# Routed experts in tiles of 128 rows, with resident weights and DMA transposes, in place of tiles of 256

### What is the reference?

```python
shared = _swiglu(x, wg_s, wu_s, wd_s) * RATIO
affinity = jax.nn.sigmoid(jnp.einsum('bsh,eh->bse', x, centroids))
biased = affinity + gate_bias
_, top_idx = jax.lax.top_k(biased, K)                      # K = 2 of E = 16
top_aff = jnp.take_along_axis(affinity, top_idx, axis=-1)
weights = top_aff / (top_aff.sum(-1, keepdims=True) + EPS)
mask = (jax.nn.one_hot(top_idx, E, dtype=x.dtype) * weights[..., None]).sum(-2)
routed = jnp.zeros_like(x)
for e in range(E):                                         # wg, wu: 512 x 256, wd: 256 x 512
    routed = routed + mask[..., e:e + 1] * _swiglu(x, wg[e], wu[e], wd[e])
return shared + routed
```

### What was edited?

Tiles have 128 slots, and there are 47 of them. The token rows are the stationary operand in the gate and up products and the weights move, 512 columns at a time; the hidden rows come out untransposed. The input rows are transposed by DMA from DRAM, the hidden rows by DMA in SBUF, and a tile's down product comes four tiles after its gate and up product. Each of the 16 experts (a run of tiles) is fetched and split once, by GpSimd, into one of eight slots; the first is loaded during the shared stage and split by ScalarE and VectorE. TensorE reads each tile's run number from a register that packs four of them; routing computes these, each run's row in the weight table and the tile at which it ends. Unused tiles run with the last expert. Zeros for the slots are stored one tile of 128 at a time.

```diff
-SLOTS = 256
+SLOTS = P
+RUN_SLOTS = 8
+PACK = 4
...
 # routing: 4 VectorE steps go, some 20 small ones come, among them
+                done.mark(dve.tensor_scalar(any_tile[:, :], tiles[:, :], 1.0, None, ALU.min))
+                done.mark(dve.tensor_tensor_scan(runs_end[:, :], one_row[:, :], any_tile[:, :], 0.0, ALU.mult, ALU.add))
+                done.mark(dve.tensor_reduce(pack_f[:, :], owner[:, :].rearrange("p (q j) -> p q j", j=PACK), AX.X, ALU.add))
+                done.mark(dve.tensor_copy(plan["tile_pack"][:, :], pack_f[:, :]))
...
 # shared stage, GpSimd
+                row = pool.value_load(run_row[0:1, 0:1], min_val=0, max_val=(E_ROUTED - 1) * P)
+                pool.dma_start(w_first[:, :], w_table[bass.ds(row, P), :]).then_inc(first_loaded, 16)
...
 # routed stage, SyncE
+                def load(q, j):
+                    sp.dma_start_transpose(xT[j][:, :, :], slot_rows[bass.ds((DEEP * q + j) * SLOTS, SLOTS), :]
+                                           ).then_inc(x_loaded[j], 16)
+                def hidden(q, j):
+                    sp.wait_ge(y_ready, DEEP * q + j + 1)
+                    sp.wait_ge(lo_ready, DEEP * q + j + 1 + 2)
+                    sp.dma_start_transpose(hidT[j][:, :, :], hid_p[j][:, :]).then_inc(hidT_loaded[j], 16)
+                def turn_of(q, j):
+                    hidden(q - 1, j)
+                    sp.wait_ge(gate_up_done, DEEP * q + j + 1)
+                    load(q, j)
...
 # TensorE
+                def gate_up_of(q, j, pack):
+                    at = at_of(pack, j)
+                    pe.wait_ge(x_loaded[j], 16 * q + 16)
+                    pe.wait_ge(hid_ready, DEEP * q + j + 1)
+                    pe.wait_ge(dn_ready, run_of(pack, j) + 1)
+                    for k in range(KC):
+                        for a, b in ((0, 0), (0, 1), (1, 0)):
+                            ins = pe.matmul(gate_up[j % 2][:, :], xT[j][:, b * KC + k, :],
+                                            w[a][:, bass.ds(at + k * 2 * F_EXP, 2 * F_EXP)], ...
+                def down(q, j, pack):
+                    pe.wait_ge(hidT_loaded[j], 16 * q + 16)
+                    pe.wait_ge(y_copied, DEEP * q + j + 1)
+                    for f in range(FC):
+                        for a, b in ((0, 0), (1, 0), (0, 1)):
+                            ins = pe.matmul(py[j % 2][:, :], hidT[j][:, a * FC + f, :],
+                                            w[b][:, bass.ds(at + GU + f * C, C)], ...
+                with pe.Fori(1, FULL) as q:
+                    before, now = packed(q - 1), packed(q)
+                    for j in range(DEEP):
+                        down(q - 1, j, before)
+                        gate_up_of(q, j, now)
...
 # ScalarE, a tile: copy_out (PSUM to y, and its store) of four tiles ago, silu, hidden_high; VectorE: product, hidden_low
...
 # GpSimd
+                def split(run):
+                    pool.wait_ge(w_loaded[run % 2], 16 * ((run + 1) // 2))
+                    if run >= RUN_SLOTS:
+                        end = pool.value_load(run_end[0:1, run - RUN_SLOTS:run - RUN_SLOTS + 1], ...
+                        pool.wait_ge(y_ready, end + DEEP)
+                    pool.tensor_copy(w[0][:, gu_at], w_f[run % 2][:, 0:GU]).then_inc(gu_hi, 1)
+                    pool.tensor_tensor(w[1][:, gu_at], w_f[run % 2][:, 0:GU], w[0][:, gu_at], ALU.subtract
+                                       ).then_inc(gu_ready, 1)
+                    pool.tensor_copy(w[0][:, dn_at], w_f[run % 2][:, GU:]).then_inc(dn_hi, 1)
+                    pool.tensor_tensor(w[1][:, dn_at], w_f[run % 2][:, GU:], w[0][:, dn_at], ALU.subtract
+                                       ).then_inc(dn_ready, 1)
+                for run in range(1, E_ROUTED):
+                    split(run)
+                    if run + 2 < E_ROUTED:
+                        fetch(run + 2)
...
 # stage_kv
-    Z_TILES = 2
+    Z_TILES = 1
```

More of the change, by code:

```diff
@@ L527, in ln_transpose, with stage_route @@
     return vector, tensor, scalar, gpsimd, aff_ready
-SLOTS = 256
-SUB = SLOTS // P
+SLOTS = P
+RUN_SLOTS = 8
 TILES_R = (2 * TOK + E_ROUTED * (SLOTS - 1)) // SLOTS
+PACK = 4
+PACKS = (TILES_R + PACK - 1) // PACK
 W_ROW = KC * 2 * F_EXP + FC * C
 GU = KC * 2 * F_EXP
-def stage_route(nc, X, xnT, rows, share, slot, w_rows, ident, centroids, gate_bias, ff_part, scales, inv_w, gu, dn,
+def stage_route(nc, X, xnT, rows, share, slot, plan, ident, centroids, gate_bias, ff_part, scales, inv_w, gu, dn,
                 w_gate_up, w_down):
@@ L549, in stage_route @@
         wide = [P, NT, E_ROUTED]
+        square = [P, E_ROUTED, E_ROUTED]
+        assert square == wide
         cent = m.sb("cent", [P, KC, E_ROUTED], F32)
@@ L558, in stage_route @@
         tile_no = m.sb("tile_no", [P, TILES_R, E_ROUTED], F32)
-        row_no = m.sb("row_no", [P, TILES_R], F32)
+        run_no = m.sb("run_no", [P, E_ROUTED, E_ROUTED], F32)
+        any_tile = m.sb("any_tile", [P, E_ROUTED], F32)
+        runs_end = m.sb("runs_end", [P, E_ROUTED], F32)
+        run_f = [m.sb(f"run_f{i}", [P, E_ROUTED], F32) for i in range(2)]
+        last_run = m.sb("last_run", [P, 1], F32)
+        unused = m.sb("unused", [P, 1], F32)
+        at_last = m.sb("at_last", [P, E_ROUTED], F32)
+        power = m.sb("power", [P, PACKS * PACK], F32)
+        pack_f = m.sb("pack_f", [P, PACKS], F32)
         earlier = m.sb("earlier", [P, P], BF16)
@@ L649, in _ @@
                 dve.memset(one_row[:, :], 1.0).then_inc(step, 1)
+                dve.memset(owner[:, :], 0.0).then_inc(step, 1)
+                for j in range(PACK):
+                    dve.memset(power[:, :].rearrange("p (q j) -> p q j", j=PACK)[:, :, j:j + 1], float(E_ROUTED ** j)
+                               ).then_inc(step, 1)
                 vector(dve)
                 done = Steps(dve, step)
-                done.n = 2
+                done.n = 3 + PACK
                 dve.wait_ge(loaded, 32)
@@ new lines, in _ @@
+                done.mark(dve.tensor_scalar(unused[:, :], tiles_end[:, E_ROUTED - 1:], -1.0, float(TILES_R),
+                                            ALU.mult, ALU.add))
+                done.mark(dve.tensor_tensor(biased[:, :, :], run_no[:, :, :],
+                                            runs_end[:, :].unsqueeze(1).to_broadcast(square), ALU.is_equal))
+                done.wait()
+                done.mark(dve.tensor_scalar(owner[:, :], owner[:, :], last_run[:, 0:1], None, ALU.min))
+                done.mark(dve.tensor_tensor(biased[:, :, :], biased[:, :, :],
+                                            any_tile[:, :].unsqueeze(1).to_broadcast(square), ALU.mult))
@@ new lines, in _ @@
+                done.mark(dve.tensor_scalar(at_last[:, :], run_no[:, :, 0], runs_end[:, E_ROUTED - 1:], unused[:, 0:1],
+                                            ALU.is_equal, ALU.mult))
+                done.wait()
+                done.mark(dve.tensor_tensor(owner[:, :], owner[:, :], power[:, :], ALU.mult))
+                done.mark(dve.tensor_tensor(picked[0][:, :, :], biased[:, :, :], expert_no[:, :, :], ALU.mult))
+                done.mark(dve.tensor_tensor(picked[1][:, :, :], biased[:, :, :],
+                                            tiles_end[:, :].unsqueeze(1).to_broadcast(square), ALU.mult))
@@ new lines, in _ @@
+                done.wait()
+                done.mark(dve.tensor_reduce(pack_f[:, :], owner[:, :].rearrange("p (q j) -> p q j", j=PACK), AX.X, ALU.add))
+                for i in range(2):
+                    done.mark(dve.tensor_reduce(run_f[i][:, :], picked[i][:, :, :], AX.X, ALU.add))
+                done.wait()
+                done.mark(dve.tensor_copy(plan["tile_pack"][:, :], pack_f[:, :]))
+                done.mark(dve.tensor_scalar(plan["run_row"][:, :], run_f[0][:, :], float(P), None, ALU.mult))
@@ L735, in _ @@
+                done.mark(dve.tensor_tensor(run_f[1][:, :], run_f[1][:, :], at_last[:, :], ALU.add))
+                done.wait()
+                done.mark(dve.tensor_copy(plan["run_end"][:, :], run_f[1][:, :]))
                 dve.wait_ge(all_ready, 1)
@@ L750, in stage_norm, with stage_shared @@
             block.gpsimd(gpsimd)
-def stage_shared(nc, X, xnT, rows, slot, slot_rows, gu, dn, w_ff, w8_ff, inv_w):
+def stage_shared(nc, X, xnT, rows, slot, slot_rows, gu, dn, w_ff, w8_ff, inv_w, w_first, run_row, w_table):
     n_exp = 2
@@ L824, in _ @@
                 pool.wait_ge(scattered, 2 * NT * 16)
+                pool.wait_ge(first_loaded, 16)
             @block.tensor
@@ L925, in _, with stage_routed @@
                                                      ALU.mult, ALU.add).then_inc(y_added, 1)
-def stage_routed(nc, slot_rows, slot_out, w_rows, w_table):
-    assert TILES_R % 2 == 1
+def stage_routed(nc, slot_rows, slot_out, tile_pack, run_row, run_end, w_first, w_table):
+    DEEP = PACK
     with ExitStack() as stack:
         m = Names(nc, stack, "routed")
[L938 to L955, removed]
@@ new lines, in stage_routed @@
```

(200 more changed lines are left out.)

128 lines of the change are left out of this document (21 added, 107 removed).

### What did one profiled run look like?

The page is one execution under the profiler, slowest core; times in us unless marked ns, Lnnn a source line. Parts: engine busy times, 40 slices in busy tenths (PEclk is TensorE's granted clock), DMA queues, the critical chain, the costliest instruction groups (busy, mean ns, idle before and its releaser), DMA issues. The chain is left out here.

```text
span 1814.5 us, 35394 instructions
## 1 busy us (share of the span) xinstructions
PE 1482.0 (82%) x9974; PEld 874.6 (48%) x9974; DVE 1337.7 (74%) x2373; ACT 1066.0 (59%) x1917; POOL 738.2 (41%) x605
## 2 busy tenths in 40 slices
PE   5969773997799999414899999999999998706777
PEld 2534372443677777312455555555555555403322
DVE  6987657786677777672688778777877877486698
ACT  3756653322555555123777776777687777344685
POOL 1017775600555555465564346435543533022000
PEclk9769955999899999756899999999999999957988
DMA  4139711723677777442465555555655555300111
GB/s 168 48 116 351 261 70 42 283 93 117 240 286 280 285 288 271 142 115 76 82 129 122 104 99 122 127 99 101 139 111 101 103 104 105 70 41 0 46 47 46
DMA packets 338347, 246.36 MB, mean 136 GB/s; under 512 B 277745, under 2 KB 290033, under 8 KB 332658
## 3 DMA queue, kind: packets, MB, share of 16 engines
q1 hardware_dynamic: 319122, 155.56, 33.8%
q0 software_dynamic: 10736, 73.93, 10.7%
q10 hardware_dynamic: 8432, 16.25, 2.3%
HBM read 125.10 MB, written 53.48 MB: 98 GB/s over the span
## 5 line engine op out<-in xcount | busy, mean ns | idle before, releaser
L1842 ACT ACTIVATE att_prob<-att_s,att_low 128x512 f32<-128x512 f32 x256 | 184.3, 720 | 166.7 <-DVE att_low L1907 166.1
L1916 DVE SCALAR_TENSOR_TENSOR att_p<-att_prob,att_inv,att_p 128x512 bf16<-128x512 f32 x256 | 230.1, 899 | 5.7 <-ACT att_p L1849 1.8
L1907 DVE CUSTOM_DVE_ANT_0 att_s<-att_bank_s,att_nmask 128x512 f32<-128x512 f32 x256 | 175.5, 686 | 57.9 <-PE att_bank_s L1745 55.6
L1759 PE MATMUL att_bank_o<-att_pT,att_V_hi 128*128 128x128 bf16 x2048 | 200.9, 220 | 2.4 <-DMA att_pT<-att_p 2.4
L1759 PEld LDWEIGHTS att_bank_o<-att_pT,att_V_hi 128*128 (+1 forms) x2048 | 169.0, 98 | 62.6 <-DMA att_pT<-att_p 3.4
L1759 PE MATMUL att_bank_o<-att_pT,att_V_lo 128*128 128x128 bf16 x1024 | 186.6, 220 | 0.0
L1849 ACT ACTIVATE att_p<-att_prob,att_inv 128x512 bf16<-128x512 f32 x256 | 181.0, 707 | 0.4 <-DVE att_inv L1912 0.4
L1996 POOL TENSOR_TENSOR att_q_lo<-att_qf,att_q_hi 128x512 bf16<-128x512 f32 x64 | 74.5, 1165 | 255.8 <-ACT att_q_hi L1836 255.7
L1213 POOL TENSOR_TENSOR routed_w_lo<-routed_w_f,routed_w_hi 128x2048 bf16<-128x2048 f32 x31 | 126.3, 4074 | 20.8 <-ACT routed_w_hi L1075 19.9
L1156 DVE TENSOR_TENSOR routed_hid_lo<-routed_hid,routed_hid_hi 128x256 bf16<-128x256 f32 x62 | 99.6, 1607 | 29.5 <-ACT routed_hid_hi L1097 28.9
L1724 PE MATMUL att_bank_q<-xnT_hi,att_wq_hi 128*128 (+1 forms) x256 | 99.0, 387 | 18.8 <-POOL att_wq_lo L2033 18.7
(11 more groups left out here) (315 smaller groups left out, 4194.1 us busy)
## 6 DMA issues: line engine op xcount, KB each, us to landing
slot_rows<-kv_zeros SPq DMA_DIRECT2D x31, 512.0 KB, 7.5
routed_xr<-slot_rows SPq DMA_DIRECT2D x31, 512.0 KB, 4.0
slot_out<-routed_y ACTq DMA_DIRECT2D x31, 512.0 KB, 2.8
ff<-w_ff SPq DMA_DIRECT2D x16, 512.0 KB, 5.8
shared_ff<-w_ff SPq DMA_DIRECT2D x32, 256.0 KB, 3.8
X<-x SPq DMA_DIRECT2D x4, 1024.0 KB, 8.9
wkv_v<-ctx_t SPq DMA_DIRECT2D x16, 256.0 KB, 2.6
w_ff<-shared_ff SPq DMA_DIRECT2D x32, 128.0 KB, 1.7
```

Source lines behind the costliest of these rows:

```text
L1759: ins = pe.matmul(bank_o[h % 2][:, i * P:(i + 1) * P], V[a][:, it % 2 * TPB + k, :], pT[N % SLOTS_P][:, c * TPB + k, :], start=(k == 0 and ...
L1842: act.activation(prob[N % SLOTS_P][:, :], s[N % SLOTS_S][:, :], ACT.Exp, scale=-1.0, bias=low[:, N:N + 1], accum_out=total[:, N:N + 1]).th ...
L1907: dve.tensor_tensor_reduce(s[N % SLOTS_S][:, :], bank_s[N % 2][:, :], nmask[:, N % TPB, :], 1.0, 3.0e38, ALU.add, ALU.min, low[:, N:N + 1] ...
L1916: dve.scalar_tensor_tensor(p[N % SLOTS_P][:, 1, :], prob[N % SLOTS_P][:, :], inv[:, N:N + 1], p[N % SLOTS_P][:, 0, :], ALU.mult, ALU.subtr ...
```

### How long did it take before?

| | |
|---|---|
| median of 3 runs | 1815.74 us (1814.53 to 1816.74) |
| profiled execution, own time / span | 1816.24 us / 1814.5 us |
| routed stage, from ScalarE's table load to its last store's landing (about) | 444.0 to 751 us |
| first expert matmul in it | 462.75 us |
| first and last of 31 GpSimd weight subtractions | 456.8 and 732.4 us |
| first gather of the combination | 752.8 us |
| busy share of the span: TensorE / VectorE / ScalarE / GpSimd | 82% / 74% / 59% / 41% |

### What happened to the run time?

The kernel now needs 3.3% less time.

The changed kernel takes 1751.09 us (1750.56 to 1770.54, 4 runs) against 1815.68 us: ratio 0.967, 95% interval 0.9604 to 0.9737, 64.6 us less. Beside a later set of runs of the kernel before it took 1761.4 us (1754.09 to 1770.11), ratio 0.9711 (0.9679 to 0.9742). Its runs spread over 20 us; the 7 of the kernel before there lie within 1.5 us. The profiled execution took 1751.48 us, span 1749.1 us.

A forecast was written before the change was run, and what follows sets the result against it. TensorE sets the routed stage's pace (about 307 us); DMA engines would bound it next: 47 x 4.0 + 56 = 244 us, plus 16 is 260, 47 less; routing gives back about 5. Forecast 1772 us, range 1722 to 1834.

The forecast's parts named there:

- TensorE's work: Routed stage: a new tile is 18 matmuls of 512 columns at 0.215 us, 3.9 us; 182 us for 47 tiles.
- The transposes leaving TensorE: Routed stage: the transposes leave TensorE for DMA, one for a tile's inputs and one for its hidden rows; not sized separately.
- The DMA engines as the next limit: Routed stage: DMA is the tighter limit, 47 tiles x 4.0 us plus 56 us for the weights, 244 us.
- 0.68 us for the store: Routed stage: each tile's 256 KB store costs 0.68 us at the store queue's rate, within the DMA sum.
- start and drain: Routed stage: 16 us added to the 244 us of DMA work, making the stage 260 us, 47 less.
- GpSimd "close to TensorE, not above it": Routed stage: GpSimd splits each of 15 experts by itself, some 10.5 us with issue, 158 us in all.
- The start: Routed stage: its start loses most of the 18.7 us before its first expert matmul.
- Routing's longer VectorE chain: Routing: the longer chain of small VectorE steps gives back about 5 us.
- fewer zeros at nothing: Zeros stored for the slots: storing fewer of them was priced at nothing.
- The load in the shared stage: Shared stage: its extra load falls into GpSimd's 90 us of idleness.
- The slower side: Routed stage: input transposes go by bytes, DMA 276 us, TensorE loses its clock; stage about 325 us, kernel 1838; slower 0.25.

### Why was the prediction right in direction and range, and too small?

The kernel was 64.6 us faster; 43.7 were forecast (1772 us, range 1722 to 1834). The routed stage gave 79.9 us where 47 were forecast, and the stretches around it lost 14 where 5 were.

**The main cause is fewer padded slots, on the engine that sets the pace.** The routed stage was bound by TensorE (97% busy at full clock in mid-stage). Tiles of 128 need 47 x 128 = 6016 slots, tiles of 256 needed 31 x 256 = 7936; the products cost 72 TensorE columns a slot either way. With 59 tiles of 128, 7552 slots, the changed kernel took 1801.45 us instead of 1751.09: 4.2 us for each added tile, with TensorE busy 99% of the windows behind the last weight split, where these tiles run. The change saves 15 such tiles' worth of slots; at that price, an estimate, 63 us (58 at 0.215 us for 512 columns), about the whole gain, while the other terms come near to cancelling: a shorter start and transposes off TensorE on one side, waits, lost clock and the stretches around the stage on the other. What a tile costs while the DMA engines are full was not measured, and the kernel before was not tried with fewer tiles of 256. That the expert's weights are fetched and split once per expert is worth little by itself: with only two of 31 fetches and splits left in, the kernel before went from 1818.05 us, its median beside these runs, to 1803.15 us. It is a part of running small tiles, which would otherwise need 47 fetches; a kernel that fetches 47 times was not tried.

**TensorE's work: held.** Forecast were 182 us for 47 tiles, at 0.215 us for each of 18 matmuls. From first matmul to last copy the stage took 217.6 us: the 182, 24.7 us of waits, and a remainder of some 11 us, in which the reduced clock and the end of the pipeline fall.

**The transposes leaving TensorE: little net gain for the inputs.** They free about 20 us of TensorE, an estimate, but TensorE then waited 21.3 us for transposes by DMA. With the inputs' transposes put back on TensorE the changed kernel took 1752.53 us, and its DMA waits were 1.7 us; its routed stage was 6 to 8 us longer (237.1 against 230.6 and 228.9 us), and what made up for that was 5 us behind the stage, which no run explains. The hidden rows never needed a transpose in the kernel before; they need one now because the weights move.

**The DMA engines as the next limit: right kind, wrong size, and this is the step that failed.** The forecast priced the engines at 244 us, with 3.33 us of all engines for a tile's two transposes: it took attention's transposes, 1.33 us each, to be of 128x512, like the hidden rows' one, and put the inputs' one of 128x1024 at 2.0. Attention's are of 128x1024: its high and low halves lie side by side in the tile that one DMA transposes. In the changed kernel the two together took 2.05 us with no weights in flight (640 to 660 us: 5.1 pairs in 52.5% of 20 us), and 2.48 us with weights in flight (480 to 620 us: 29.7 pairs in 52.5% of 140 us). With 2.05 and the forecast's 0.68 us for the store the same sum is 47 x 2.73 + 56 = 184 us, near TensorE's 182, and with 16 us for start and drain a stage of 200 us, 107 less than before. The stage measured 228.9 us, 79.9 less. The 29 us between are what the sum had at nothing: TensorE waited 24.7 us, and beside the weights the transposes took longer. The likely reading is that two nearly equal limits do not overlap freely: the engines were full from 480 to 620 us (queue shares of 52.5, 40.6 and 17.8%), and input transposes, which land 3.4 us after issue without weights in flight, took 7.1 us. Without the input transposes the kernel took 1734.34 us and TensorE's DMA waits fell from 21.3 to 7.0 us.

That the forecast erred no more than it did, and on this side, is in part luck. With 2.05 us for the two transposes, and its own 5 us for routing, it would have been about 1714 us, 37 too low and below its range; with 2.48 us, 1734 us, 17 too low. The transposes' excess stood in for waits that the sum left out.

**GpSimd "close to TensorE, not above it": held.** Its 15 splits took 170 us (forecast 158), and with the input transposes left out the stage became 18 us shorter (210.6 us) behind the same splits. It is close, though: in a second profile of the changed kernel TensorE waited 3.9 us for splits.

**The start: held.** Table load to first expert matmul fell from 18.7 to 6.9 us.

**Routing's longer VectorE chain, and fewer zeros at nothing: held.** Forecast were 5 us, and the shared stage began 5.1 us later. The slot numbers, which routing has ready ahead of its new steps, were done at 307.3 us before and 307.6 after, so the new steps are what took the time, and storing fewer zeros gave nothing.

**The load in the shared stage "falls into GpSimd's idleness": wrong.** GpSimd had the time, the DMA engines did not: from 315 to 335 us of the kernel before their share was 0.90 to 0.99. Ahead of the scatters, the 1.5 MB delay the first pieces of the FP8 weights; ScalarE waits 2.7 and 3.1 us for them ahead of the activation that empties a bank of PSUM (where TensorE's results land) for TensorE, and the stage takes 138.0 us, 4.5 more than before. With the load behind the scatters it took 132.7 us.

**The slower side.** It put the stage at 325 us: 276 us of DMA work, with 2.67 us for an input transpose, and a lost clock on top. Neither came in that size: an input and a hidden transpose together took 2.05 to 2.48 us, and all that is lost between TensorE's 182 us and the 217.6 measured, beside its waits, is 11 us. The clock fell only behind gaps: in the longest, 6.95 us without a matmul that end at 485.98 us, the mean granted clock was 0.82 from 480 to 485 us and 0.50, the lower of the two levels, in the next 5 us; from 490 us it was whole again.

**Left open.** After the first gather the changed kernel lost 4.8 us, 4.0 of them behind attention's last transpose (254.1 against 250.1 us), in code that did not change. The granted clock in attention's last 16 us was 0.68 against 0.89, and 1.00 in the variant with TensorE transposes, which took 250.3 us there; why it differs was not tried. It is no chance of one profile: behind that last transpose all five profiles of the changed kernel and its variants, other than that with TensorE transposes, took 254.1 or 254.2 us, with a clock of 0.68. Nor was it settled why the changed kernel's runs spread over 20 us; TensorE's waits for transposes differ between profiles (16.1 and 21.3 us in two of the changed kernel, of 1754.09 and 1751.48 us; 33.4 us with only the first expert's load moved, of 1763.39 us), but they do not order the times.

### What carries over to other kernels?

When an engine is full, first count what it computes for nothing: here a quarter of the slots were padding that smaller tiles do not need, and at the measured price of a tile that is about the gain; each expert's weights are kept resident so that more tiles do not mean more fetches, though a kernel with a fetch for each small tile was not tried. Work moved from the full engine to the DMA queues is free only while these have room when it must arrive: add up the queues' shares in that stretch, with the shape of the transfer read from the code, and not from the shape of an operand beside it. A prefetch belongs behind the transfers that the running stage waits for, even where its issuing engine is idle.

### What did the runs show of the hardware?

A DMA transpose of 128x1024 in SBUF took about 1.33 us of all engines (attention's, in the kernel before), and one of 128x1024 from DRAM with one of 128x512 in SBUF 2.05 us together, with no weights in flight. If the two of 128x1024 cost the same, 0.72 us is left for the small one, an estimate. The Trainium skill, "DMA: Bandwidth & Descriptors", section "Latency and other measured facts", gives 261 GB/s for a transpose with a non-contiguous middle dimension and 350 to 400 GB/s for a contiguous one; this case's trace does not reach either: 59 transposes moved 11.66 MB in 52.5% of 140 us, 159 GB/s, beside other queues, and with no weights in flight 2.01 MB in 52.5% of 20 us, 191 GB/s.

The mean DMA share of a window can exceed 1 (1.13 at 540 to 560 us), since packets of several queues are counted side by side. And a full share does not by itself mean that TensorE waits much: with the inputs loaded plainly it was 1.01 from 500 to 620 us, and TensorE was busy 114.86 of the 120 us.
